# x's convolution partly on VectorE, D on TensorE, and a reordered last group

**Profile.** One profiled execution on the slowest core, in us unless ns is written; L12 is line 12 of the kernel. 1 busy time (PEld: TensorE's weight loads), 2 busy tenths in 40 slices (PEclk: granted clock), 3 DMA queues, 4 the chain that ended last, 5 costly groups with the idle time before them and its releaser, 6 DMA issues. The chain is left out here.

```text
span 254.1 us, 5206 instructions
## 1 busy us (share of the span) xinstructions
PE 214.3 (84%) x1787; PEld 161.3 (63%) x1787; DVE 150.5 (59%) x399; ACT 146.2 (58%) x354; POOL 58.9 (23%) x72
## 2 busy tenths in 40 slices
PE   3586999899989999999999999999997990694514
PEld 2326799544878994458999744789993450683213
DVE  1759214320947126489495382898647249879792
ACT  1690366683844468549872673888344547145554
POOL 7004024920400035030013130401033023253020
PEclk9999999999999999999999999999997999597555
DMA  6993000004000000130000005100000070000011
GB/s 177 324 233 101 3 0 4 0 3 166 3 0 3 0 3 1 43 126 3 3 3 0 3 0 168 42 0 5 3 3 0 1 206 0 3 0 1 0 43 44
DMA packets 10426, 10.91 MB, mean 43 GB/s; under 512 B 2073, under 2 KB 8445, under 8 KB 9889
## 3 DMA queue, kind: packets, MB, share of 16 engines
q1 hardware_dynamic: 9690, 10.42, 13.2%
q10 hardware_dynamic: 662, 0.03, 0.2%
q0 software_dynamic: 48, 0.13, 0.2%
HBM read 9.49 MB, written 1.08 MB: 42 GB/s over the span
## 5 line engine op out<-in xcount | busy, mean ns | idle before, releaser
L511 ACT ACTIVATE hid<-bank,slot_bias 128x128 f32<-128x128 f32 x128 | 36.1, 376 | 22.7 <-PE bank L1230 16.6
L1286 PE MATMUL bank<-down,hid 128*128 x256 | 35.1, 281 | 0.9 <-ACT hid L511 0.9
L1228 PE MATMUL bank<-x_hi,up_hi 128*128 128x128 f16 (+1 forms) x144 | 31.2, 249 | 1.7 <-DVE up_lo L764 1.6
L1286 PEld LDWEIGHTS bank<-down,hid 128*128 128x128 f32 x256 | 31.1, 192 | 1.2 <-issue 1.1
L1230 PE MATMUL bank<-x_hi,up_lo 128*128 128x128 f16 (+1 forms) x144 | 31.2, 249 | 0.0
L1229 PE MATMUL bank<-x_lo,up_hi 128*128 128x128 f16 (+1 forms) x144 | 31.2, 249 | 0.0
L973 DVE TENSOR_TENSOR_SCAN mixer<-dA_bc,ident 128x512 f32<-128x512 f32 x16 | 23.5, 1511 | 11.1 <-DMA dA_bc<-dA_dram 11.1
L1343 PE MATMUL bank<-c_hi,in_hi 128*128 128x512 f16 (+1 forms) x64 | 24.9, 389 | 0.9 <-ACT xbc L564 0.9
L1344 PE MATMUL bank<-c_lo,in_hi 128*128 128x512 f16 (+1 forms) x64 | 24.8, 388 | 0.0
L1345 PE MATMUL bank<-c_hi,in_lo 128*128 128x512 f16 (+1 forms) x64 | 24.8, 387 | 0.0
L421 POOL TENSOR_TENSOR rr<-ms,minus_half 128x4 f32<-128x4 f32 (+1 forms) x10 | 9.8, 977 | 54.5 <-DVE ms L1024 54.5
(11 more groups left out here) (234 smaller groups left out, 453.0 us busy)
## 6 DMA issues: line engine op xcount, KB each, us to landing
dA_bc<-dA_dram SPq DMA_DIRECT2D x4, 1024.0 KB, 4.8
x_tok<-in_x SPq DMA_DIRECT2D x4, 256.0 KB, 4.3
up_nat<-in_L_cond_ew SPq DMA_DIRECT2D x1, 1024.0 KB, 8.5
out_dram<-y_out SPq DMA_DIRECT2D x3, 256.0 KB, 5.8
w_nat<-in_L_ffn_w SPq DMA_DIRECT2D x2, 256.0 KB, 3.7
in_nat<-in_L_attn_in_proj_w SPq DMA_DIRECT2D x1, 384.0 KB
up_nat<-in_L_cond_sw SPq DMA_DIRECT2D x1, 256.0 KB, 5.8
down<-in_L_cond_sw SPq DMA_DIRECT2D x1, 256.0 KB, 8.8
```

The source lines that it names most:

```text
L511: ins = act.activation(hid[:, u % 4, at], bank[u % 2][:, at], ACT.Gelu_apprx_tanh, bias=slot_bias[:, b, k, c:c + 1], scale=1.0 / (XS * WS))
L1228: mm(dst, w_hi, m_hi, start=True, stop=False)
L1286: ins = mm(dst, hid[:, u % 4, c * L:(c + 1) * L], down[:, bass.ds(e_at[u] + c * DM, DM)], start=(c == 0), stop=(c == HC - 1))
```

**Old kernel.**

- time, median of 3 (lowest to highest): 254.56 us (254.09 to 254.76)
- profiled execution: time, span: 255.81 us, 254.1 us
- PE busy: 214.3 us (84%)
- DVE busy: 150.5 us (59%)
- ACT busy: 146.2 us (58%)
- POOL busy: 58.9 us (23%)
- line 973, the 16 scans: busy; idle before, for the DMA of the decays: 23.5 us; 11.1 us
- GpSimd's x·D, line 397: 4 of 2.55 us

**Reference program.**

```python
xBC = causal_conv(x @ in_proj.T, conv_w)     # 4 taps, depthwise, 256 + 128 + 128 channels
xBC = silu(xBC + conv_b)                     # split into xs, B, C
h   = h * dA[t] + dt * outer(x_t, B_t)       # for every head (4) and step
y   = h @ C_t + D * xs                       # 4 heads of 64
y   = y * silu(z); y = y * rsqrt(mean(y*y) + EPS) * norm_w
r   = c + y @ out_proj.T                     # c: the experts' output; then x + r
e   = gelu(cond @ W_proj + b) @ W_u + r @ W_e
# feed-forward, twice: rmsnorm, round to 8 bits, times ternary weights, + bias; gelu between
out = r + bitlinear(gelu(bitlinear(e, w1, b1)), w2, b2)
```

**Change tried.**

- The taps of x's 256 channels leave TensorE: x is projected once without taps (two products of three parts), ScalarE multiplies with the last tap, and VectorE adds the three other taps from PSUM. B and C keep their four taps on TensorE. Fewer tap weights are prepared.
- TensorE adds x·D: a diagonal matrix of D times x opens the heads' bank in each pair of sequences, in place of GpSimd's product and VectorE's addition.
- In the last group the decays are spread by TensorE into PSUM and scanned from there, without DRAM; all four mixes of that group are VectorE's.
- The scales of both quantizations are computed in another way, with the reciprocal before the power. The whole-number step of the last values is done in the copy out of PSUM, behind a single-precision transpose.
- The order of work changes: scans and mixes alternate in pairs, output projections stand together, and after the loop the feed-forward net of the last group but one is mostly behind the last group's steps.

```diff
-            def conv_proj(g, n):
-                j = CONV[n]
...
+            def x_proj(g, j):
+                if g:
+                    pe.wait_ge(s["rT_ready"], g)
+                    pe.wait_ge(s["e_ready"], g)
+                pe.wait_ge(s["in_ready"], len(IN_PARTS))
+                w, at = slice(X0 + j * P, X0 + (j + 1) * P), slice(g * GT, (g + 1) * GT)
+                three(bank[4 + j][:, :], in_hi[:, w], in_lo[:, w], c_hi[:, at], c_lo[:, at]).then_inc(s["xr_psum"], 1)
+            def last_tap(g, j):
+                act.activation(xbc[:, j, :], bank[4 + j][:, :], ACT.Copy, scale=conv_w_sb[:, j, KW - 1:KW])\
+                    .then_inc(s["x_tap_ready"], 1)
+            def silu_x(g, j):
+                act.wait_ge(s["x_conv_ready"], g * XC + j + 1)
+                act.activation(xbc[:, j, :], xbc[:, j, :], ACT.Silu, bias=col(C_CB + j),
+                               scale=1.0 / (CS * IS)).then_inc(s["x_ready"], 1)
+            def conv_x(g, k):
+                back = KW - 1 - k
+                for j in range(XC):
...
+                    acc = xbc[:, j, :].rearrange("p (b t) -> p b t", t=L)[:, :, back:]
+                    raw = bank[4 + j][:, :].rearrange("p (b t) -> p b t", t=L)[:, :, 0:L - back]
+                    ins = v.scalar_tensor_tensor(out=acc, in0=raw, scalar=conv_w_sb[:, j, k:k + 1], in1=acc,
+                                                 op0=ALU.mult, op1=ALU.add)
...
             def heads(g, b):
+                if b % 2 == 0:
+                    for j in range(JI):
+                        mm(bank[4 + p][:, j * 2 * L:(j + 1) * 2 * L], D_diag[:, j, :], xbc[:, j, pair_cols(p)],
+                           start=(j == 0), stop=False)
...
             def gate_y(g, p):
-                link(v.tensor_tensor(y_g[:, :, at], bank[4 + p][:, :].rearrange("q (j n) -> q j n", j=JI),
-                                     xD[:, :, at], ALU.add))
-                v.tensor_tensor(y_g[:, :, at], y_g[:, :, at], z_act[:, :, at], ALU.mult).then_inc(s["y_g_ready"], 1)
+                y = bank[4 + p][:, :].rearrange("q (j n) -> q j n", j=JI)
+                v.tensor_tensor(y_g[:, :, at], y, z_act[:, :, at], ALU.mult).then_inc(s["y_g_ready"], 1)
...
+            def broadcast_dA(b):
...
+                for h in range(NH):
+                    r = b * NH + h
+                    ins = mm(bank[3 - b % 2][:, h * L:(h + 1) * L], dA_all[:, r:r + 1].broadcast_to([P, P]),
+                             ident[:, :], start=True, stop=True)
+                ins.then_inc(s["dA_psum"], 1)
...
             f, m = LAST - 1, LAST
+            broadcast_dA(0)
+            broadcast_dA(1)
+            conv_proj(m, 1, range(KW))
+            transpose_q1(f)
+            z_proj(m, 0)
+            z_proj(m, 1)
+            broadcast_dA(2)
             c_dot_b(m)
+            broadcast_dA(3)
+            ffn_up(f, 0)
+            ffn_up(f, 1)
             transpose_x(m, 0)
             transpose_x(m, 1)
...
+            ffn_up(f, 2)
+            ffn_up(f, 3)
             for p in range(GP):
                 mix_condition(m, p)
...
-            for b in range(GB):
-                transpose_q2(f, b)
-            ffn_down(f)
             for p in range(GP):
                 transpose_q1(m, p)
                 for b in batches(p):
                     ffn_up(m, b)
+            for b in range(GB):
+                transpose_q2(f, b)
+            ffn_down(f)
```

More of the change, by code:

```diff
@@ L187, in build @@
         uw_parts = sb("uw_parts", [P, 3, P], bf16)
-        in_tap = [xD[:, i, :].rearrange("p (c d) -> p c d", d=DM) for i in range(2)]
+        in_tap = [taps[:, k // 2, k % 2 * BC:(k % 2 + 1) * BC].rearrange("p (c d) -> p c d", d=DM) for k in range(KW)]
         h_buf = sb("h_buf", [P, GB, F])
@@ L198, in build @@
         wscale = sb("wscale", [P, 2])
[L199 to L206, removed]
+        ssq = sb("ssq", [P, 2, 2, GB])
+        amax = sb("amax", [P, 2, 2, GB])
+        ms = sb("ms", [P, 2, 2, GB])
+        rr = sb("rr", [P, 2, 2, GB])
+        cl = sb("cl", [P, 2, 2, GB])
+        inv = sb("inv", [P, 2, 2, GB])
+        qm = sb("qm", [P, 2, 2, GB])
+        qs = sb("qs", [P, 2, 2, GB])
+        qk = sb("qk", [P, 2, 2, GB])
+        wmean_127 = sb("wmean_127", [P, 2])
         e_grp = sb("e_grp", [P, GB, DM])
+        e_sq = sb("e_sq", [P, GT])
         q1_f = sb("q1_f", [P, GT])
@@ L311, in send @@
                              y_out[:, span(p), :]).then_inc(s["out_sent"], 16)
-            for g in range(NG):
+            for g in range(LAST):
                 spread_decays(g)
@@ L664, in _ @@
                 f, e = g - 1, g + 1
-                decay_exps(g)
-                silu_x(g, 0)
-                silu_x(g, 1)
+                step_exp(g)
+                step_log(g)
+                decay_exp(g)
+                last_tap(g, 0)
+                last_tap(g, 1)
+                silu_bc(g, 0)
+                silu_bc(g, 1)
                 if f >= 0:
                     copy_q1_T(f)
[L671 to L674, removed]
+                silu_z(g, 0)
+                silu_x(g, 0)
+                silu_z(g, 1)
+                silu_x(g, 1)
                 copy_g(g)
@@ L714, in _ @@
             f, m = LAST - 1, LAST
+            act.preload_act_table_set("gelu_and_others")
+            squares(m, 0)
+            squares(m, 1)
+            gelu(f, 0)
+            gelu(f, 1)
+            copy_r_T(m, 0)
+            copy_r_T(m, 1)
+            copy_e(m, 0)
+            squares_1(m, 0)
+            copy_e(m, 1)
+            squares_1(m, 1)
+            gelu(f, 2)
+            gelu(f, 3)
             squares_2(f, 0)
             squares_2(f, 1)
-            squares(m, 0)
+            copy_q1_T(m, 0)
             squares_2(f, 2)
-            squares(m, 1)
+            copy_q1_T(m, 1)
             squares_2(f, 3)
             for p in range(GP):
[L722 to L725, removed]
+                for b in batches(p):
+                    gelu(m, b)
+                for b in batches(p):
+                    squares_2(m, b)
             for b in range(GB):
                 copy_q2_T(f, b)
-            for p in range(GP):
-                copy_q1_T(m, p)
-            gelu(m, 0)
-            gelu(m, 1)
-            squares_2(m, 0)
-            squares_2(m, 1)
-            gelu(m, 2)
-            gelu(m, 3)
-            squares_2(m, 2)
-            squares_2(m, 3)
-            for p in range(GP):
-                for b in batches(p):
-                    whole_2(m, b)
-                for b in batches(p):
-                    copy_q2_T(m, b)
+            for b in batches(1):
+                copy_q2_T(m, b)
         @block.vector
@@ L972, in scan @@
                         dve.wait_ge(s["y_psum"], g * GB)
-                v.tensor_tensor_scan(out=mixer[:, b, :], data0=dA_bc[:, b, :],
+                if g == LAST:
+                    dve.wait_ge(s["dA_psum"], b + 1)
+                    decays = bank[3 - b % 2][:, :]
+                else:
+                    dve.wait_ge(s["dA_in"], 16 * (g + 1))
+                    decays = dA_bc[:, b, :]
+                v.tensor_tensor_scan(out=mixer[:, b, :], data0=decays,
                                      data1=ident4[:, :, :].rearrange("p h t -> p (h t)"), initial=0.0,
@@ L1035, in scales, with scales_out @@
-                link(v.scalar_tensor_tensor(out=qm[:, k, at], in0=inv[:, k, at], scalar=127.0, in1=rr[:, k, at],
+                order.wait(inv_at[g, k, p])
+                qm_at[g, k, p] = order.step(v.scalar_tensor_tensor(
+                    out=qm[:, g % 2, k, at], in0=rr[:, g % 2, k, at], scalar=127.0 / 1e-5 * math.sqrt((DM, F)[k]),
+                    in1=inv[:, g % 2, k, at], op0=ALU.mult, op1=ALU.min))
+            def scales_out(g, k, p=None):
+                at = span(p)
+                link(v.scalar_tensor_tensor(out=qs[:, g % 2, k, at], in0=amax[:, g % 2, k, at],
+                                            scalar=math.sqrt((DM, F)[k]), in1=rr[:, g % 2, k, at],
@@ L1138, in _ @@
                     largest_2(f, 3)
[L1139 to L1140 removed]
+                    inverses(f, 1)
+                add_slots(e, 0)
                 if f >= 0:
[L1142 to L1144 removed]
+                    scales_in(f, 1)
+                    round_2(f, 0)
+                    round_2(f, 1)
+                    whole_2(f, 0)
+                    whole_2(f, 1)
                 mean_square(g)
                 if f >= 0:
+                    round_2(f, 2)
+                    round_2(f, 3)
+                    whole_2(f, 2)
+                    whole_2(f, 3)
+                add_residual(g)
+                if f >= 0:
+                    scales_out(f, 1)
                     copy_q2_T(f, 0)
                     copy_q2_T(f, 1)
[L1149 removed]
+                second_parts(e, 0)
                 if f >= 0:
@@ L1161, in _ @@
             f, m = LAST - 1, LAST
-            mix(m, 0)
-            mix(m, 1)
-            largest_2(f, 0)
-            largest_2(f, 1)
+            scan(m, 0)
```

(112 more changed lines are left out.)

404 lines of the change are left out of this document (200 added, 204 removed).

**Outcome.** The kernel now needs 5.6% less time.

The changed kernel took 240.59 us (median of 4 runs, 238.97 to 241.11) against 254.66 us for the kernel before, run beside it. The ratio is 0.9436, 95% interval 0.9391 to 0.9482: 14 us, or 5.6%, faster. Some executions are disturbed and take some per cent longer: the ratios leave them out, the medians of the experiments' table do not, and the profile of the kernel with the last decays by DRAM is of such an execution, which shows in its long start (54.76 us). The profiled execution took 238.97 us, with a span of 237.2 us.

What follows compares the result with a forecast made beforehand. TensorE was taken to bound the kernel up to 199 us, then a chain of dependent steps on VectorE, TensorE and ScalarE. Gains of 6.3 + 1.5 + 6.5, about 14 us, gave 240 us, range 233 to 248.

Steps and rivals of the forecast that it cites:

- TensorE's time in the first three groups: First three groups: 18 of 24 half-precision products of x's channels leave TensorE at 0.21 us each, 3.8 us less a group.
- D's products on TensorE: First three groups: four 256-column single-precision products with D, about 0.43 us each, add 1.7 us a group to TensorE.
- net of 6.3 us for three groups: First three groups: 3.8 us less and 1.7 us more on TensorE, net 2.1 us gained a group, 6.3 us for three.
- The start: Before the groups: shorter preparation of the projection weights gives 1 to 2 us, entered in the sum as 1.5.
- The last group: Last group and tail: earlier scans' remainder, heads' overlap, shorter gating and quantization chains gain 6.5 us together.
- The term for the scans' earlier start: Last group: scans start some 5 us earlier without DRAM; convolution steps (2.9 us) and two mixes (1.7 us) eat nearly all.
- The overlap of the heads with the mixes and the shorter gating: Last group: the heads' 3.68 us overlap the mixes, about 2 us; one pass less in each gating, about 1.4 us.
- the shorter chains of quantization: Last group: shorter quantization chains, with the former group's conversions moved behind the last group's, gain about 3 us.
- The way to the other side: Every group and tail: x's path comes too late, stalling x's transposes, and the tail crowds VectorE; slower, chance 0.05.
- The crowded tail: Tail, part of the slower case: postponed steps crowd VectorE, which would end near 257 us; chance of slower 0.05.

**Why the prediction was right.**

**The main cause** is TensorE's time in the first three groups. In the second of them TensorE was busy for 47.28 of 48.13 us before, and the change took 18 half-precision products of 500 to 512 columns per group out of it. With those taps of x put back on TensorE alone the changed kernel took 255.48 us, 0.998 of the kernel before, in place of 241.45 us, 0.947 of it: 13 us slower. The three groups became 12.1 us longer, while VectorE and ScalarE had less to do. Eighteen products at the spacing that the timeline shows, 0.215 us, are 3.9 us a group, 11.6 us for three. The prediction said 3.8 us a group and 11.4.

The spacing is that of these rows, from TensorE's timeline in the changed kernel (start, duration; each starts 0.21 or 0.22 us behind the last, although each is 0.38 us long):

```profile
188.61 0.38 PE L1449 MATMUL bank<-c_hi,in_hi 128*128 128x512 f16 x1
188.83 0.38 PE L1450 MATMUL bank<-c_lo,in_hi 128*128 128x512 f16 x1
189.04 0.38 PE L1451 MATMUL bank<-c_hi,in_lo 128*128 128x512 f16 x1
```

The Trainium skill, "TensorE: Matmul & The Clock Gate", section "Back-to-back issue gap", gives N / 2.4 + 2.5 ns for the isolated gap, 216 ns for 512 columns; the trace agrees with its 0.215 us. The same section names about 131 ns for a sustained stream of such products, and the trace does not show that.

**D's products on TensorE were priced right where TensorE never waits, and by luck.** The prediction took 1.7 us for each of three groups, 5.1 us. With D's products left out, or D moved back to GpSimd and VectorE, the groups became 0.2, 1.7 and 1.7 us shorter: 3.6 us. In the first group the products fill time in which TensorE would wait 1.5 us for VectorE's mixes. The price came from the heads' row, 3.68 us for 32 instructions, which ran at a granted clock of 0.51. At 1.00 sixteen of them take 1.02 us (114.14 to 115.16 us in the changed kernel), so the same sum from there would give 1.0 us a group; but D's instructions are of another shape, and four of them, two products, take 0.96 us (113.18 to 114.14), 1.9 us a group. The slow clock and the other shape cancelled.

Over all, this part makes the kernel slower: with D moved back it took 237.16 us, 0.980 of the changed kernel.

The prediction's net of 6.3 us for three groups became 7.7 us. The taps gave 12.1 and D took 3.6; the other 0.8 us went the wrong way, and no run takes the new order of work or the new chains of quantization away to show which of them it was.

**The start.** The prediction said 1 to 2 us for the shorter preparation of weights; the two profiles show 3.1 us (52.18 and 49.08 us). But with that preparation unchanged the start took 48.8, 49.0, 49.1, 50.4, 50.5 and 50.6 us in six profiles (and 54.8 in a disturbed one). The kernel before had a granted clock of 1.00 from 20 to 30 us, as the three last of these had, and against them it is 1.6 to 1.8 us: the 1.5 us of the sum. The rest is the difference between executions.

**The last group came near in sum, 6.1 us for 6.5, through errors that cancel and some luck.** The term for the scans' earlier start was much too small. The prediction said that they would start 5 us earlier without DRAM, and that four convolution steps and two more mixes on VectorE, 4.6 us, would eat nearly all of it. They started 8.7 us earlier, and at the end of VectorE's mixes 7.2 us were left.

- The way of the decays took 9.6 us from the last decay to the first scan in the kernel before, 1.7 us now. Of the 9.6 us, 2.3 went by before TensorE transposed them, and 6.8 between the end of the copy out of PSUM and the first scan, by way of DRAM. With DRAM put back the first scan came 7 us later and the last piece was 4.6 us longer, about 1.6 us of it through a low clock.
- From the first scan to the end of the mixes the kernel before took 10.6 us and the changed one 12.1, 1.5 us more in place of 4.6. The four convolution steps took 2.7 us and two waits for TensorE 1.2. But two scalings of h (1.3 us) had moved out, the first scan took 1.2 us in place of 2.50, and four mixes took 2.49 us where two had taken 2.33 while GpSimd did the two others. The prediction had put 1.7 us for the two more mixes.
- Luck: the last group began at a granted clock of 0.51 in the profile of the kernel before and at 1.00 in that of the changed one. In another profile of the changed kernel, with an edit only at the very end, a clock of 0.61 there made the last mean square 1.3 us late. So the change itself gained about 4.8 us in the last piece rather than 6.1. With 7.7 us for the groups and 1.7 for the start this makes 14.2 us (an estimate), where the medians differ by 14.1.

The overlap of the heads with the mixes and the shorter gating gained less than predicted, 1.4 us in place of 3.4: from the end of VectorE's mixes to the last mean square it was 6.95 us before (218.50 to 225.45) and 5.59 after (200.47 to 206.06). The D products stand in this stretch: without them it was 4.5 us. In the kernel before, TensorE had waited 7.9 us for the mixes and then ran the heads at half its clock (first row: busy for 0.62 of 8.50 us; second row: a granted clock of 0.51, that is 1.2 GHz):

```profile
209.50:218.00 8.50, 0.62 (x6) 0.39 (x4) 8.50 (x10) 5.18 (x10) 3.31 (x2) 0.81 0.00 0
218.00:221.70 3.70, 3.65 (x33) 3.33 (x33) 3.08 (x5) 0.04 (x1) 0.00 (x0) 0.51 0.02 4
```

In the changed kernel the same work is done at 1.00, or 2.4 GHz:

```profile
196.80:202.30 5.50, 4.31 (x43) 3.07 (x41) 4.27 (x8) 0.63 (x1) 0.00 (x0) 1.00 0.01 3
```

Sixteen instructions of the heads take 1.09 us there; 32 took 3.68 us before. The Trainium skill, "TensorE: Matmul & The Clock Gate", section "What's actually happening", says that the clock has these two levels and that TensorE's own recent activity decides between them; the trace agrees here, 0.51 after 7.9 us of waiting and 1.00 where TensorE had been kept busy; the last section has a place where equal activity in the 3 us before was followed by either level.

Against these gains stands what the prediction left out. It counted 3 us of gain for the shorter chains of quantization and the former group's feed-forward work moved behind the last group's. The chains gained 2.7 us, and the moved work cost 5.1 us at the very end, where VectorE was busy for 12.32 us in place of 8.09. Two waits come with the moved work, 1.8 us of TensorE for the former group's output and 2.1 us of VectorE for its store. With both removed it took 5.4 us in place of 7.9 from the former group's output to the end. So they explain up to 2.5 of the 5.1 us, a part of which may be the higher clock in that run (1.00 in place of 0.72). The rest is put down to the moved steps themselves; no run took them away one by one.

**The way to the other side** did not come about in the three groups: there x's path over ScalarE and VectorE never held TensorE. The waits of its matmuls were 1.1 us between 50 and 95 us and 2.9 us between 93 and 183 us, all of them for VectorE's `c_grp` and `c_lo` (the experts' sum and its low halves), and none for x. In the last group its first D product waited 1.2 us for `x_dt`, which stands behind the scans in VectorE's order. The crowded tail, the other half of that rival, is real, as the 5.1 us show, but it was smaller than the gains.

**What to carry to other kernels.**

Where one engine is busy for 98% of a stage, move work by its spacing in the timeline, not by its duration, and the stage shortens by that product almost exactly; a linear factor moved to an engine with room (the taps of a convolution to VectorE) is worth more than an addition moved onto the full engine (D to TensorE). Before pricing a product into a full engine, look whether it falls into one of its few waits: there it is free. In the tail, where nothing fills the engines, cut the piece at its steps and sum the stretches; a good total can hide a gain of 11 us and a loss of 5. Before two profiles are compared stretch by stretch, compare the granted clock at the head of each stretch: here a fall in five profiles of eight was worth 1.3 us or more, enough to turn the sign of what D's move did in the last group and to halve what the two waits seemed to cost.

**What had not been expected of the hardware.**

- Equal work before it did not bring an equal clock. In the 3 us before the last group TensorE was busy for 1.24 to 1.25 us in the seven profiles of the changed kernel and its variants, and in the 3 us behind that mark it was busy all the time. Yet the granted clock was 1.00 there in three of them and 0.50, 0.51, 0.55 and 0.61 in the four others. The cause stays open.
- The length of the start does not follow the clock one way. With a fall of the granted clock to 0.74 or 0.75 in the stretch from 20 to 30 us the changed kernel and the one without the two waits reached group 1 after 48.78 to 49.08 us; three kernels that kept 1.00 there (x's taps back on TensorE, D moved back, D's products left out) took 50.37 to 50.62 us; the one with D moved back prepares no diagonal matrices. With the last decays by DRAM the clock was 0.55 there and 0.59 in the next 10 us, and the start 54.76 us. The cause stays open.
- A wait of TensorE costs twice: with the decays sent through DRAM the scans ended 3.0 us later, and the last mean square came 5.5 us later, at a granted clock of 0.79.
- Some of VectorE's steps took longer beside GpSimd's. In the kernel before, one scan of each group took 2.85, 1.55, 2.85 and 2.50 us, where the others took 1.2, and one mix 1.73 us, where the others took 0.68. Each of them began while GpSimd formed x·D or mixed. But other scans that ran beside the same x·D took 1.2 us. No run separates this.
